# Attention loop of a graph network: how TensorE signals, and when results are taken out

## The chip, the core and the metric

One core of a Trainium2 chip runs the whole program in one launch. The metric is device time in microseconds from first to last instruction, with what the launch adds around it; the engines are TensorE (PE, with its weight loads as PEld), VectorE (DVE), ScalarE (ACT), GpSimd (POOL) and SyncE (SP, which here only issues DMAs).

## The reference

Four graph layers, each on a layer-normalised input with a residual, over 3125 nodes of 128 features and 100,000 edges sorted by destination. The change lies in the third layer, attention per feature over the edges that end in a node:

```python
f_src = feat @ W_src.T + b_src; f_dst = feat @ W_dst.T + b_dst; f_v = feat @ W_v.T + b_v
a = f_src[src] + f_dst[dst]
e = where(a >= 0, a, 0.2 * a)
ex = exp(e - segment_max(e, dst)[dst])
sa = ex / segment_sum(ex, dst)[dst]
rst = segment_sum(f_v[src] * sa, dst)
```

## The kernel before

The attention layer walks the sorted edges in 196 chunks of 512 edges (four tiles of 128), features on the partitions and edges along the free axis. Each engine has its own loop over the chunks, unrolled by four, and the loops are held together by semaphores alone. A maximum that restarts at each segment is kept by a scan, and numerator and denominator by two more scans that rescale where the maximum grows. A chunk c goes through these steps:

- **GpSimd** (L627, called at L692) gathers 128 rows of source and value features for each of the four tiles into `G`, one of four slots. It may refill a slot when TensorE has read both halves (`ga` and `gv` of the chunk four back).
- **SyncE** loads the rows of destination features, the cut mask and the segment ordinals (L531, L519, L522), four chunks ahead, behind `dif`; and stores the result (L540) of the chunk two back, behind `ev`.
- **TensorE, `front`** (L1026, L1027): transposes the gathered source rows into a PSUM bank and adds the destination rows by a one-hot product with `HM`; the last of these matmuls signals `ga`. It is done one chunk ahead of what follows.
- **ScalarE, `fifth`** (L1352) waits for `ga` and makes the 0.8 part of the leaky slope; it signals `ge`.
- **TensorE, `lift`** (L1032) waits for `ge`, adds that part to the bank and signals `leaky`.
- **VectorE, scan** (L2103) waits for `leaky` and runs the maximum into `RB`; it signals `gfront`. Every second chunk a copy of the last column goes ahead of it (L2101), behind `dif`.
- **TensorE, dif** (L1057, L1058) waits for `gfront`, subtracts the maximum from the bank and signals `dif`; the same bank pair is then lifted for the next chunk.
- **TensorE, `values`** (L715) transposes the gathered values into PSUM and signals `gv`.
- **ScalarE** (L1370 to L1374) waits for `dif`, splits the difference by sign and takes both exponentials; L1371 signals `gx`, which the front two chunks on waits for, as it uses the same bank, and L1374 signals `gp`.
- **VectorE, one chunk later**: `weighted` (L2075, behind `gp` and `gv`), `denominator` (L2083, behind `back` of two chunks before), `heads` for two chunks on (L2065, makes `HM`), `numerator` (L2088).
- **TensorE, `turn_back`** (L715) transposes numerator and denominator of chunk c-2 into two PSUM banks and signals `back`; **ScalarE, `take_out`** (L1359, twice) copies them into `OSF`, behind `back` and the store that used the buffer before, and signals `ev`.

Each of TensorE's five signals is hung on the last matmul of its step, as in

```python
last.then_inc(ga, 1)
```

In TensorE's queue the order is front(c+1), dif(c), lift(c+1), values(c+1), turn_back(c-2); in ScalarE's fifth(c+1), L1370 to L1374 of c, take_out(c-2). Early in the kernel GpSimd scatters edge weights to the DRAM matrix `adj_d` (L637), with sums that TensorE makes (L773, read by VectorE at L1775).

## Time and profile before

| | |
|---|---|
| median of 3 runs | 3936.92 us (3899.82 to 3944.93) |
| profiled execution, its own time | 3942.17 us |
| span of the profiled execution | 3940.4 us |
| busy, share of the span | PE 56%, PEld 35%, DVE 44%, ACT 26%, POOL 41% |
| mean granted TensorE clock | 0.744 |
| DMA | 732.57 MB, 186 GB/s over the span |

Busy shares are means over stages with different limits, and a matmul's end is modelled, so a row's end on PE is an estimate. "Remote" as the end of a wait means that the profile has no instruction for the signal; "issue" means that it shows nothing to wait for. A group's idle time is that of its engine just before it.

### The profile page before, as it was taken

Reading aid. Unit: us, or ns where it says so; the run is one execution under the profiler, and the core shown is the slowest. Engines: PE = TensorE matmul, PEld = TensorE weight load, DVE = VectorE, ACT = ScalarE, POOL = GpSimd, SP = SyncE. Lnnn points to the kernel's source line nnn. Section 1 sums busy time; section 2 is a strip of 40 time slices with the busy share of each in tenths; the row PEclk is TensorE's granted clock in tenths of the full one; section 3 lists DMA queues with packets and bytes.
Section 4 is the critical chain, followed back from the end, with each engine's and each line's share of the span. In section 5 each row is a group of like instructions: output and inputs, shape, how many; then the busy total and the mean of one; then the engine's idle time right before and its main releaser. Section 6 shows DMA issues by size and latency. Waiting matters only on the chain.

```text
span 3940.4 us, 37099 instructions
## 1 busy us (share of the span) xinstructions
PE 2213.0 (56%) x11354; PEld 1383.6 (35%) x11508; DVE 1741.0 (44%) x2705; ACT 1016.8 (26%) x1883; POOL 1612.4 (41%) x1664
## 2 busy tenths in 40 slices
PE   3111111101114666778999577677777777777589
PEld 2000000000011223454545355555555555555445
DVE  6111211212144223333534366666666666666553
ACT  0000000000002322201211255455445555545430
POOL 3666766666760000002001555455555555555400
PEclk7555555555556778788999788888888888888789
DMA  9999400000015987853287577777777777777524
GB/s 387 368 332 367 171 2 1 2 1 2 1 26 209 391 299 281 277 149 95 101 289 228 152 211 210 203 207 207 204 197 218 207 214 207 211 207 207 168 90 138
DMA packets 511172, 732.57 MB, mean 186 GB/s; under 512 B 70774, under 2 KB 366641, under 8 KB 511076
## 3 DMA queue, kind: packets, MB, share of 16 engines
q1 hardware_dynamic: 439512, 617.11, 47.6%
q0 software_dynamic: 65680, 109.05, 10.7%
q10 hardware_dynamic: 5884, 5.21, 0.4%
q8 instruction: 50, 0.82, 0.1%
q14 instruction: 46, 0.38, 0.0%
HBM read 402.27 MB, written 328.90 MB: 186 GB/s over the span
## 4 chain that ended last, share of the span: by engine, by line
PE 36%; another core or an unknown queue 30%; DVE 9%; issue 8%; DMA 8%; ACT 8%; SPq 0%; ACTq 0%; POOL 0%; DVEq 0%
PE PS L715 8%; DMA G<-adj_d 7%; PE PS L1032 5%; PE PS L1002 4%; PE PS L1011 4%; PE PS L1027 3%; DVE V L1767 2%; PE PS L1057 2%; PE PS L855 2%; ACT M L1352 2%; ACT OSF L1359 1%; DVE V L1768 1%; PE PS L1026 1%; PE PS L1125 1%
## 5 line engine op out<-in xcount | busy, mean ns | idle before, releaser
L627 POOL DMA_INDIRECT G<-tab_sv,src_e x784 | 768.2, 980 | 704.0 <-PE PS L715 470.9
L637 POOL DMA_INDIRECT adj_d<-D,place x782 | 760.5, 973 | 406.9 <-issue 237.0
L771 PE MATMUL PS<-G,V 128*128 128x4 bf16 x391 | 41.8, 171 | 906.4 <-issue 572.6
L1032 PE MATMUL PS<-M,ident 128*128 128x512 f32 x392 | 280.4, 805 | 421.5 <-ACT M L1352 339.1
L771 PEld LDWEIGHTS PS<-G,V 128*128 128x128 bf16 x391 | 33.7, 104 | 992.8 <-issue 624.3
L2103 DVE TENSOR_TENSOR_SCAN RB<-mring,RB,PS 128x512 f32<-128x512 bf16 x196 | 250.8, 1279 | 218.3 <-PE PS L1032 209.9
L1775 DVE TENSOR_REDUCE D<-PS 128x8 f32<-128x24 f32 x98 | 17.5, 179 | 725.7 <-remote 660.9
L2083 DVE TENSOR_TENSOR_SCAN HTx<-PS,HTx,D 128x512 f32<-128x512 f32 x196 | 251.1, 1281 | 136.6 <-remote 89.4
L1359 ACT ACTIVATE OSF<-PS 128x512 f32<-128x512 f32 x392 | 212.4, 593 | 342.4 <-PE PS L715 172.1
L1027 PE MATMUL PS<-VT 128*128 128x128 f32 x1568 | 289.9, 287 | 0.0
L627 POOL DMA_INDIRECT wlast<-wsum_d,last_i x25 | 23.8, 952 | 612.4 <-DVE last_i L2016 605.1
L1437 ACT ACTIVATE bg<-PS 128x512 bf16<-128x512 f32 x2 | 1.2, 597 | 1046.1 <-PE PS L817 1045.7
L1032 PEld LDWEIGHTS PS<-M,ident 128*128 128x128 f32 x392 | 80.1, 233 | 513.7 <-ACT M L1352 404.7
L1027 PEld LDWEIGHTS PS<-VT 128*128 128x128 f32 x1568 | 256.5, 206 | 0.0
L2088 DVE TENSOR_TENSOR_SCAN ST<-PS,ST,M 128x512 f32<-128x512 f32 x196 | 250.2, 1277 | 0.0
L1026 PE MATMUL PS<-ident,G 128*128 128x128 f32 x784 | 226.7, 289 | 18.2 <-DMA G<-tab_sv,src_e 13.8
L1352 ACT ACTIVATE M<-PS 128x512 f32<-128x512 f32 x196 | 117.2, 598 | 359.8 <-remote 296.3
L1057 PE MATMUL PS<-RB,nident 128*128 128x512 f32 x392 | 202.8, 599 | 4.2 <-DVE RB L2103 3.8
L1767 DVE TENSOR_TENSOR V<-PS,G 128x1024 bf16<-128x1024 f32 x98 | 119.2, 1217 | 139.2 <-remote 103.3
L715 PEld LDWEIGHTS PS<-ident,G 128*128 128x128 f32 x784 | 128.0, 176 | 148.9 <-issue 147.6
L678 POOL DMA_INDIRECT run_d<-AH,head_i x25 | 24.1, 962 | 358.1 <-ACT AH L1574 352.6
L1469 ACT ACTIVATE X<-G 128x512 f32<-128x512 f32 (+1 forms) x151 | 98.2, 665 | 225.6 <-DMA G<-adj_d 225.6
(423 smaller groups left out, 4693.1 us busy)
## 6 DMA issues: line engine op xcount, KB each, us to landing
frac_d<-OSF SPq DMA_DIRECT2D x196, 512.0 KB
adj_d<-RB SPq DMA_DIRECT2D x7, 12800.0 KB, 43.3
G<-adj_d SPq DMA_DIRECT2D x161, 512.0 KB
run_d<-RB SPq DMA_DIRECT2D x4, 12992.0 KB
VT<-run_d SPq DMA_DIRECT2D x196, 256.0 KB
wts_d<-X SPq DMA_DIRECT2D x149, 256.0 KB, 6.4
mring<-cut_d SPq DMA_DIRECT2D x196, 128.0 KB
HTx<-seg_d SPq DMA_DIRECT2D x196, 128.0 KB
```

The costliest lines, as they stand in the source:

```text
L627: pool.indirect_dma_start(dest, None, table, bass.IndirectOffsetOnAxis(ap=idx, axis=0)).then_inc(done, 16)
L637: pool.indirect_dma_start(adj_d, bass.IndirectOffsetOnAxis(ap=place[:, 2 * w + k:2 * w + k + 1], axis=0), pay[:, w, k, :], None).then_inc( ...
L715: last = nc.tensor.transpose(PS[:, bank, k * P:(k + 1) * P], b, ident[:, :])
L1026: nc.tensor.matmul(o, G[:, h, k, 0:F], ident[:, :], is_transpose=True, start=k == 0, stop=False, skip_group_check=True)
L1027: last = nc.tensor.matmul(o, GZ[:, h, k, :], HM[:, q, k * P:(k + 1) * P], start=False, stop=False, skip_group_check=True)
L1032: nc.tensor.matmul(PS[:, q, :], ident[:, :], Ee[:, q, :], start=False, stop=True, skip_group_check=True).then_inc(leaky, 1)
L1057: nc.tensor.matmul(PS[:, q, :], nident[:, :], RB[:, q * CE:(q + 1) * CE], start=False, stop=False, skip_group_check=True)
L1359: last = nc.scalar.activation(OSF[:, q, :, o:o + F], PS[:, b, :].rearrange("p (k f) -> p k f", f=F), ACT.Copy)
L1767: v.tensor_tensor(T[:, 0:n * WIN].rearrange("p (w e) -> p w e", e=WIN), rows, keys[:, :, 0, :].to_broadcast([P, n, WIN]), ALU.is_equal)
L2083: v.tensor_tensor_scan(DN[:, q, :], PS[:, 4 + q, :], D01[:, q, CE:2 * CE], DN[:, 1 - q, CE - 1:CE], ALU.mult, ALU.add).then_inc(gback, 1)
L2088: v.tensor_tensor_scan(ST[:, q, :], PS[:, 4 + q, :], NV[:, q, :], ST[:, 1 - q, CE - 1:CE], ALU.mult, ALU.add).then_inc(gback, 1)
L2103: v.tensor_tensor_scan(RB[:, e0 + 1:e0 + CE + 1], mring[:, h, :], PS[:, q, :], RB[:, e0:e0 + 1], ALU.add, ALU.max).then_inc(gfront, 1)
```

## The change

TensorE's five semaphores `ga`, `leaky`, `dif`, `gv`, `back` go. In their place it runs two drains a chunk, instructions that end when the engine is empty, and these signal: `fronts` after the front, which also stands for the turn-back ahead of it, and `difs` after dif, values and lift, which now come in this order (before: dif, lift, values). ScalarE's `fifth` and `take_out` and VectorE's `denominator` wait for `fronts`; everything that waited for `leaky`, `dif`, `gv`, and GpSimd's gathers, wait for `difs`. ScalarE takes out chunk c-3 (before: c-2), right after `fifth` and ahead of the exponentials (before: behind them), and SyncE stores c-3. VectorE runs `heads` ahead of `weighted` (before: between denominator and numerator). VectorE's copy at L2101 loses its own wait.

```diff
@@ -546,10 +543,10 @@
                     for h in range(R):
                         c = i * R + h
                         if not last:
-                            sp.wait_ge(dif, c + 1)
+                            sp.wait_ge(difs, c + 2)
                             load(h, c + R)
-                        if not (first and h < 2):
-                            store(h % 2, c - 2)
+                        if not (first and h < 3):
+                            store(1 - h % 2, c - 3)
                 body(0, True, False)
                 sp.wait_ge(tfg, 16 * EB)
                 for b in range(1, EB):
@@ -558,7 +555,7 @@
                 with nc.Fori(1, IT - 1, engines=(sp.engine,), head_slot={sp.engine: 0}) as i:
                     body(i, False, False)
                 body(IT - 1, False, True)
-                for c in (NC - 2, NC - 1):
+                for c in (NC - 3, NC - 2, NC - 1):
                     store(c % 2, c)
 
 
@@ -685,8 +682,7 @@
                 for c in range(NC):
                     h = c % R
                     if c >= R:
-                        pool.wait_ge(ga, c - R + 1)
-                        pool.wait_ge(gv, c - R + 1)
+                        pool.wait_ge(difs, c - R + 1)
                     for k in range(CT):
                         t = c * CT + k
                         rows_of(G[:, h, k, :], tab_sv, src_n[:, t:t + 1], ggath[h])
@@ -1024,52 +1020,58 @@
                     for k in range(CT):
                         o = PS[:, q, k * P:(k + 1) * P]
                         nc.tensor.matmul(o, G[:, h, k, 0:F], ident[:, :], is_transpose=True, start=k == 0, stop=False, skip_group_check=True)
-                        last = nc.tensor.matmul(o, GZ[:, h, k, :], HM[:, q, k * P:(k + 1) * P], start=False, stop=False, skip_group_check=True)
-                    last.then_inc(ga, 1)
+                        nc.tensor.matmul(o, GZ[:, h, k, :], HM[:, q, k * P:(k + 1) * P], start=False, stop=False, skip_group_check=True)
+                    pe.drain().then_inc(fronts, 1)
 
                 def lift(q, c):
                     pe.wait_ge(ge, c + 1)
-                    nc.tensor.matmul(PS[:, q, :], ident[:, :], Ee[:, q, :], start=False, stop=True, skip_group_check=True).then_inc(leaky, 1)
+                    nc.tensor.matmul(PS[:, q, :], ident[:, :], Ee[:, q, :], start=False, stop=True, skip_group_check=True)
 
                 def values(h, c, young):
 
                     q = h % 2
                     if not young:
                         pe.wait_ge(gback, GB * (c - 2) + 1)
-                    turn4(6 + q, [G[:, h, k, F:2 * F] for k in range(CT)]).then_inc(gv, 1)
+                    turn4(6 + q, [G[:, h, k, F:2 * F] for k in range(CT)])
 
                 def turn_back(q, c, young):
                     pe.wait_ge(gback, GB * c + GB)
                     if not (young and q == 0):
                         pe.wait_ge(ev, c)
                     turn4(2, [ST[:, q, k * P:(k + 1) * P] for k in range(CT)])
-                    turn4(3, [DN[:, q, k * P:(k + 1) * P] for k in range(CT)]).then_inc(back, 1)
+                    turn4(3, [DN[:, q, k * P:(k + 1) * P] for k in range(CT)])
 
                 def body(i, first, final):
                     for h in range(R):
                         c, q = i * R + h, h % 2
                         if not (final and h == R - 1):
                             front(i + (h + 1) // R, (h + 1) % R, c + 1, first and h < 1)
+                        else:
+                            pe.drain().then_inc(fronts, 1)
 
                         pe.wait_ge(gfront, GF * c + 1)
                         if q == 0:
                             pe.wait_ge(carried, i * (R // 2) + h // 2 + 1)
                         nc.tensor.matmul(PS[:, q, :], nident[:, :], RB[:, q * CE:(q + 1) * CE], start=False, stop=False, skip_group_check=True)
-                        nc.tensor.matmul(PS[:, q, :], nidentb[:, :], mring[:, h, :], start=False, stop=True, skip_group_check=True).then_inc(dif, 1)
+                        nc.tensor.matmul(PS[:, q, :], nidentb[:, :], mring[:, h, :], start=False, stop=True, skip_group_check=True)
                         if not (final and h == R - 1):
+                            values((h + 1) % R, c + 1, first and h < 1)
                             lift(1 - q, c + 1)
-                            values((h + 1) % R, c + 1, first and h < 1)
+                        pe.drain().then_inc(difs, 1)
                         if not (first and h < 2):
                             turn_back(q, c - 2, first)
                 front(0, 0, 0, True)
+                values(0, 0, True)
                 lift(0, 0)
-                values(0, 0, True)
+                pe.drain().then_inc(difs, 1)
                 body(0, True, False)
                 with nc.Fori(1, IT - 1, engines=(pe.engine,), head_slot={pe.engine: 0}) as i:
                     body(i, False, False)
                 body(IT - 1, False, True)
+                pe.drain().then_inc(fronts, 1)
                 for c in (NC - 2, NC - 1):
                     turn_back(c % 2, c, False)
+                    pe.drain().then_inc(fronts, 1)
 
             st = {"mm": 0, "gr": 0, "inv": 0, "tv": 0}
 
@@ -1346,25 +1348,28 @@
             def att_pass():
                 def fifth(q, c, young):
 
-                    act.wait_ge(ga, c + 1)
+                    act.wait_ge(fronts, c + 1)
                     if not young:
-                        act.wait_ge(leaky, c - 1)
+                        act.wait_ge(difs, c - 1)
                     nc.scalar.activation(Ee[:, q, :], PS[:, q, :], ACT.Relu, scale=-0.8).then_inc(ge, 1)
 
                 def take_out(q, c, k):
-                    act.wait_ge(back, c + 1)
+                    act.wait_ge(fronts, c + 5)
                     if k is not None:
                         act.wait_ge(odma[q], 16 * k)
                     for b, o in ((2, 0), (3, F)):
                         last = nc.scalar.activation(OSF[:, q, :, o:o + F], PS[:, b, :].rearrange("p (k f) -> p k f", f=F), ACT.Copy)
                     last.then_inc(ev, 1)
 
-                def body(i, first, final):
+                def body(i, young, final):
+                    first = young and i == 0
                     for h in range(R):
                         c, q = i * R + h, h % 2
                         if not (final and h == R - 1):
                             fifth(1 - q, c + 1, first and h < 1)
-                        act.wait_ge(dif, c + 1)
+                        if not (first and h < 3):
+                            take_out(1 - q, c - 3, None if young and c < 5 else i * 2 + (h - 3) // 2)
+                        act.wait_ge(difs, c + 2)
                         if not (first and h < 2):
                             act.wait_ge(gback, GB * (c - 2) + GB)
                         nc.scalar.activation(D01[:, q, CE:2 * CE], PS[:, q, :], ACT.Relu, scale=-1.0)
@@ -1372,17 +1377,14 @@
                         act.wait_ge(gx, c + 1)
                         nc.scalar.activation(D01[:, q, CE:2 * CE], D01[:, q, CE:2 * CE], ACT.Exp, scale=-1.0)
                         nc.scalar.activation(PS[:, 4 + q, :], PS[:, 4 + q, :], ACT.Exp, scale=-1.0).then_inc(gp, 1)
-                        if first and h >= 2:
-                            take_out(q, c - 2, None)
-                        elif not first:
-                            take_out(q, c - 2, i * 2 + h // 2 - 1)
                 fifth(0, 0, True)
                 body(0, True, False)
-                with nc.Fori(1, IT - 1, engines=(act.engine,), head_slot={act.engine: 0}) as i:
+                body(1, True, False)
+                with nc.Fori(2, IT - 1, engines=(act.engine,), head_slot={act.engine: 0}) as i:
                     body(i, False, False)
                 body(IT - 1, False, True)
-                for c in (NC - 2, NC - 1):
-                    take_out(c % 2, c, NC // 2 - 1)
+                for c in (NC - 3, NC - 2, NC - 1):
+                    take_out(c % 2, c, c // 2)
 
             for t in range(2):
                 o = t * 13
@@ -2071,13 +2073,13 @@
 
                     q = h % 2
                     dve.wait_ge(gp, c + 1)
-                    dve.wait_ge(gv, c + 1)
+                    dve.wait_ge(difs, c + 1)
                     v.tensor_tensor(NV[:, q, :], D01[:, q, CE:2 * CE], PS[:, 6 + q, :], ALU.mult).then_inc(gback, 1)
 
                 def denominator(h, c, young, chunk0):
                     q = h % 2
                     if not young:
-                        dve.wait_ge(back, c - 1)
+                        dve.wait_ge(fronts, c + 3)
                     if not chunk0:
                         dve.wait_ge(gback, GB * c)
                     v.tensor_tensor_scan(DN[:, q, :], PS[:, 4 + q, :], D01[:, q, CE:2 * CE], DN[:, 1 - q, CE - 1:CE], ALU.mult, ALU.add).then_inc(gback, 1)
@@ -2093,21 +2095,17 @@
                     for h in range(R):
                         c, q, hb = i * R + h, h % 2, (h - 1) % R
                         has_back = not (first and h < 1)
-                        dve.wait_ge(leaky, c + 1)
+                        dve.wait_ge(difs, c + 1)
                         e0 = q * CE
                         if q == 0:
-                            if not (first and h == 0):
-                                dve.wait_ge(dif, c)
                             v.tensor_copy(RB[:, 0:1], RB[:, 2 * CE:2 * CE + 1]).then_inc(carried, 1)
                             dve.wait_ge(carried, i * (R // 2) + h // 2 + 1)
                         v.tensor_tensor_scan(RB[:, e0 + 1:e0 + CE + 1], mring[:, h, :], PS[:, q, :], RB[:, e0:e0 + 1], ALU.add, ALU.max).then_inc(gfront, 1)
-                        if has_back:
-                            weighted(hb, c - 1)
-                        if has_back:
-                            denominator(hb, c - 1, first and h < 3, first and h < 2)
                         if not (final and h >= 2):
                             heads(i + (h + 2) // R, (h + 2) % R, c + 2)
                         if has_back:
+                            weighted(hb, c - 1)
+                            denominator(hb, c - 1, first and h < 3, first and h < 2)
                             numerator(hb, c - 1)
                 heads(0, 0, 0)
                 heads(0, 1, 1)
```

## Rows read from the trace of the kernel before

**Rows 1.** Windows, attention loop: from:to, length, busy us per engine, clock, DMA share, GB/s.
```profile
2231.00:3726.00 1495.00, 1079.40 (x5552) 790.05 (x5649) 976.91 (x1074) 749.58 (x1370) 768.45 (x784) 0.84 0.73 205
```

**Rows 2.** Groups, 2231 to 3727 us: count | busy, mean ns | idle before, releasers.
```profile
L627 POOL DMA_INDIRECT G<-tab_sv,src_e x764 | 749.2, 981 | 697.2 <-PE PS L715 470.9 <-issue 213.2 <-PE PS L1027 10.7
...
L1352 ACT ACTIVATE M<-PS 128x512 f32<-128x512 f32 x195 | 116.6, 598 | 344.3 <-remote 296.3 <-PE PS L1027 25.8 <-issue 20.7
...
L1032 PEld LDWEIGHTS PS<-M,ident 128*128 128x128 f32 x390 | 79.6, 233 | 512.7 <-ACT M L1352 404.7 <-issue 105.7
```

**Rows 3.** View of line 1352: what ended ScalarE's idle time before it (us, times).
```profile
  remote: 296.3, 79
```

**Rows 4.** Timeline, 2800 to 2826 us: start, length, engine, line, operation, [idle before <-releaser].
```profile
2807.31 0.39 PE L1027 MATMUL PS<-VT 128*128 128x128 f32 x2
...
2807.54 1.02 PE L1057 MATMUL PS<-RB,nident 128*128 128x512 f32 x2
...
2807.74 0.60 ACT L1352 ACTIVATE M<-PS 128x512 f32<-128x512 f32 x1 [0.55 <-issue]
...
2808.61 1.02 PE L1032 MATMUL PS<-M,ident 128*128 128x512 f32 x2
2808.91 0.60 ACT L1370 ACTIVATE D<-PS 128x512 f32<-128x512 f32 x1 [0.57 <-PE PS L1058]
...
2809.47 0.60 PE L715 MATMUL PS<-ident,G 128*128 128x128 f32 x4
...
2809.67 1.28 DVE L2103 TENSOR_TENSOR_SCAN RB<-mring,RB,PS 128x512 f32<-128x512 bf16 x1 [0.41 <-PE PS L1032]
...
2809.91 0.60 PE L715 MATMUL PS<-ident,ST 128*128 128x128 f32 x4
...
2810.56 0.58 ACT L1374 ACTIVATE PS<-PS 128x512 f32<-128x512 f32 x1
...
2810.78 0.27 PE L1026 MATMUL PS<-ident,G 128*128 128x128 f32 x1
...
2810.83 0.94 POOL L627 DMA_INDIRECT G<-tab_sv,src_e  x1 [0.69 <-PE PS L715]
...
2811.18 0.69 DVE L2075 TENSOR_TENSOR M<-D,PS 128x512 f32<-128x512 f32 x1 [0.22 <-ACT PS L1374]
...
2811.80 1.28 DVE L2083 TENSOR_TENSOR_SCAN HTx<-PS,HTx,D 128x512 f32<-128x512 f32 x1
...
2811.89 0.39 PE L1027 MATMUL PS<-VT 128*128 128x128 f32 x2
...
2812.11 1.02 PE L1057 MATMUL PS<-RB,nident 128*128 128x512 f32 x2
...
2813.00 0.67 DVE L2065 TENSOR_TENSOR VT<-HTx,head_e 128x512 f32<-128x512 bf16 x1
...
2813.59 1.28 DVE L2088 TENSOR_TENSOR_SCAN ST<-PS,ST,M 128x512 f32<-128x512 f32 x1
2814.79 0.95 POOL L627 DMA_INDIRECT G<-tab_sv,src_e  x1 [0.30 <-issue]
2816.81 0.60 ACT L1352 ACTIVATE M<-PS 128x512 f32<-128x512 f32 x1 [3.92 <-remote]
...
2817.46 2.08 PE L1032 MATMUL PS<-M,ident 128*128 128x512 f32 x2 [4.32 <-ACT M L1352]
```

**Rows 5.** Timeline, 500 to 545 us, while GpSimd scatters: a matmul and its reader.
```profile
523.85 0.17 PE L773 MATMUL PS<-G,V 128*128 128x4 bf16 x1
...
535.74 0.18 DVE L1775 TENSOR_REDUCE D<-PS 128x8 f32<-128x24 f32 x1 [12.26 <-remote]
```

**Rows 6.** View of line 78, TensorE's closing drain: ns min/median/max, first and last start.
```profile
L78 PEldq DRAIN  x1: 1428/1428/1428, 3935.6 to 3935.6; - x1
```

**Rows 7.** Timeline, 3935.5 to 3940.4 us: TensorE's last matmul.
```profile
3936.76 0.22 PE L1293 MATMUL PS<-bq,onesb 96*128 96x128 bf16 x1
```

**Rows 8.** DMA issues: out<-in, queue, count, KB each, median us to landing.
```profile
cnt_d<-OSF SPq DMA_DIRECT2D x16, 512.0 KB, 6.3
```

More of the change, by code:

```diff
@@ L316, in build @@
         carried = sem("carried")
-        leaky = sem("leaky")
-        back = sem("back")
         ev = sem("ev")
         odma = [sem(f"odma{q}") for q in range(2)]
-        ga = sem("ga")
-        gv = sem("gv")
+        fronts = sem("fronts")
         ge = sem("ge")
@@ L328, in build @@
         hm = sem("hm")
-        dif = sem("dif")
+        difs = sem("difs")
         segm = sem("segm")
```

## The prediction

> **What bounds the kernel now.** I read the page first for the shares, then the stretches, the groups of the longest stretch, and its instructions in order of time. No engine is busy more than about half of the span, so no engine's total is the bound; the stage that holds the change has to be read for its waits.
>
> The attention loop runs from 2231 to 3726 us: 1495 us of the span's 3940.4 for 196 chunks, 7.63 us a chunk [rows 1]. In it TensorE is busy 1079 us, VectorE 977, GpSimd 768, ScalarE 750, the DMA engines 0.73: again nothing is full. The groups say who waits [rows 2]: the first activation of a chunk, L1352 (`fifth`), starts late by 344 us, 296 of it behind "remote", a signal that the profile can't give to an instruction; TensorE's L1032 (`lift`) then waits 405 us for that same activation. The line's own view counts these waits: 79, in 196 chunks [rows 3].
>
> The timeline of two neighbouring chunks shows it [rows 4]. In the prompt chunk the front's last matmuls (L1027) end at 2807.31 + 0.39 = 2807.70, and L1352, which waits for their signal `ga`, starts at 2807.74, 0.04 us later. In the next chunk they end at 2811.89 + 0.39 = 2812.28, and L1352 starts at 2816.81, 4.53 us later, after 3.92 us idle. Its other wait (`leaky`, two lifts back) was over long before. TensorE can't help itself: after the dif matmuls its next one, `lift`, waits for L1352. Lost with it is clock: the lift pair takes 1.02 us in the prompt chunk, and 2.08 us after the stall, as at the lower of the two clock levels (1.2 against 2.4 GHz), and the granted mean of the loop is 0.84 [rows 1, 4].
>
> What holds the signal? VectorE is done at 2814.87; after that only GpSimd and DMAs work: GpSimd issues the chunk's four gathers (first start 2810.83, last end 2815.74), and the signal comes 1.07 us after the last. The same is seen where GpSimd scatters early in the kernel: a matmul ending at 524.02 is followed by its reader, L1775, at 535.74, 11.7 us later [rows 5]. Other engines' signals pass in that time: ScalarE's L1374 ends at 2811.14, inside the first gather, and VectorE's L2075 starts at 2811.18 [rows 4]. So what is late is a signal hung on a matmul while GpSimd issues indirect DMAs, in part of the chunks; why, no row says.
>
> **The change, part by part.** Let T be the time at which a chunk's second drain signals.
>
> *Five matmul signals become two drains.* The price of a drain is an emptied TensorE. Matmuls now overlap: the front's last ends 0.17 us after the next L1057 has started, the lift's last 0.16 us after the transposes that follow it have started [rows 4]. The one drain of TensorE that the trace shows, at the end of the kernel, ends at 3935.6 + 1.43 = 3937.03, the last matmul at 3936.98: 0.05 us of its own [rows 6, 7]. After it the next weights no longer load under a matmul: at most the 0.23 us mean of L1032's loads, at least 0 [rows 2]; I take 0.12, about a load at full clock. So 0.16 + 0.05 + 0.12 = 0.33 us a drain, with 0.21 as the low end and, as the high one, the row's whole 1.43 us [rows 6], which was mostly waiting for queued matmuls.
>
> TensorE's chunk at full clock, from L1057 to L1057, is 2812.11 - 2807.54 = 4.57 us: dif 1.07, lift 0.86, values 0.44, turn-back 0.87, front 1.33 [rows 4]. With two drains: 5.23.
>
> *One signal now comes later.* `difs` stands for four signals, and comes behind values, lift and drain, 0.44 + 0.86 + 0.33 = 1.63 us after dif. Behind it wait ScalarE's L1370, VectorE's next scan, SyncE's three loads and GpSimd's gathers. The loads and gathers are for chunks three or four ahead and have the room. ScalarE has not: L1370 starts at about T + 0.13 (an estimate: three of the 0.04 us steps from a signal to its reader, for the three waits ahead of it), L1371 ends two 0.60 us activations later, T + 1.33 at most (I take 1.22, since activations overlap a little), and the next front waits for that. TensorE gets there at T + 0.12 + 0.87 = T + 0.99 and sees the signal 0.04 us after it is sent, at T + 1.26. So it waits 0.27 us: 5.50 a chunk.
>
> *VectorE's order changes.* `heads` moves ahead of `weighted`, to where VectorE waits for L1374 (T + 2.36: 2.23 us from L1370's start to L1374's end). From there weighted 0.62, denominator 1.20, numerator 1.28 [rows 4] end at T + 5.5. So VectorE is level with TensorE, and the move costs nothing while L1374 is that late; without that cover it would still only be the same 0.59 us in another place.
>
> *Evacuation and store a chunk later.* ScalarE takes out c-3 right after `fifth`, two activations of the size of L1370's 0.60 us, in the 2.8 us before T that it would wait anyway; there it no longer stands behind L1374. In its queue L1370 stands behind it, so a late take-out or a store not landed holds the chunk. SyncE issues the store of c-3 after the loads, with its data long there. A store of the same size, also out of OSF, lands in 6.3 us [rows 8]; the buffer comes round some 7.5 us after issue, so it is free, with about 1 us of room.
>
> *Others.* GpSimd needs 4 x (0.98 + 0.30) = 5.12 us a chunk [rows 2, 4]: below 5.5, but it will now be nearly always issuing, while fronts signals. The DMA share would be 0.73 x 7.63 / 5.9 = 0.94, which includes waiting inside bursts: a reason to add. L1032's loads also wait 106 us for nothing that is shown [rows 2], 0.54 us a chunk; I keep 0.4 of it, since part may be the late signal under another name.
>
> **The sum.** 5.50 + 0.4 = 5.9 us a chunk, if a drain's signal is prompt. 196 x 5.9 = 1156 us against 1495: 339 less. The profiled execution took 3942 us with what lies around its span, 5 more than the median of the runs (3937), so 3942 - 339 - 5 = 3598, say **3600**. Ends: drains at 0.21 and no allowance, about 5.3, give 3480; drains at twice my value and the whole 0.54, 4.57 + 1.32 + 0.27 + 0.54 = 6.7, give 3755.
>
> **Rivals.** *The drain is held as the matmul was* (slower). The place is `fronts`, in the midst of GpSimd's batch in every chunk, where now 79 of 196 are hit. Held until 1.07 us after the batch of 4.91, it comes at T + 6.1. If only the signal is late: + fifth 0.60, lift 0.86, drain 0.33 = 7.9, or 3990. If the drain itself doesn't end, dif, values, lift and drain come after it: 6.1 + 1.07 + 0.44 + 0.86 + 0.33 = 8.8, or 196 x 8.8 - 1495 = 230 more: 4170, and with a lift at half clock (1.05 more) 4370. It decides once a drain is held over 7.63 - 5.9 = 1.7 us a chunk. For it: no row shows a drain of TensorE while GpSimd issues, and if what is late is the matmul's real completion, a drain must wait it out. Against it: other engines' signals pass, and the prompt chunk shows a matmul signalling in 0.04 us, so neither array nor receiver is blocked as such.
>
> The row on this: 4.53 us from a matmul's end to its reader, 0.04 in the chunk before [rows 4]. The Trainium skill, "PSUM — Partial Sum Buffer", section "Engine vs sequencer instructions", says that an increment on the matmul itself fires on its completion, and that a drain waits until the engine is fully idle. By that rule a late signal would be a late completion, there would be nothing for drains to save, and this rival's 4170 would hold; the trace has the reader 4.5 us behind the modelled end, which can't tell the two apart.
>
> *Prompt drains that are dear* (no change): at 1.43 us each, 4.57 + 2.86 + 0.27 = 7.7 us a chunk, 3950. Against it: the 0.05 us tail of that drain.
>
> **How the numbers follow.** Forecast 0.70, dear drains 0.09, held drains 0.21. About 2% (79 us) can be told from no change, so faster means under 3858, slower over 4016. All of the forecast's range is faster, dear drains are the same, held drains nearly all slower: 0.70, 0.09, 0.21. The forecast's own range is 3480 to 3755; to leave out no more than 2 in 10 it must reach over the dear drains, 3985.
>
> **What would show it.** Right: L1352's "remote" idle gone, the granted clock near 1.0 in the loop, the loop 1040 to 1310 us long, drains that end within 0.1 us of the last matmul. GpSimd's wait for TensorE small, VectorE and TensorE near 90% busy. Wrong by the held drain: TensorE stands between L1027 and L1057 in every chunk until about 1 us after the fourth gather. Wrong by size: L1026 waiting for L1371 well over 0.3 us, L1359 for stores, or drains of over 1 us.

## The result, and the profile after

The changed kernel takes 3784.43 us (median of 10 runs, 3768.12 to 3804.28), the kernel before on the same chip 3915.63 us (10 runs): a ratio of 0.9655, 95% interval 0.9621 to 0.9688. Its profiled execution took 3789.19 us (span 3787.5), mean granted clock 0.787. Forecast were 3600 us and a range of 3480 to 3985. The sign held. The time lies in that range only because the range had been stretched over a rival: the forecast's own ends, 3480 and 3755, were missed. Only 131 us of the 337 forecast against the median came, so the size was wrong.

The attention loop answers to [rows 1]; the columns are the same.

```profile
2231.00:3580.00 1349.00, 1035.86 (x5597) 675.89 (x5695) 999.95 (x1081) 742.87 (x1375) 819.58 (x801) 0.97 0.74 229
```

1349 us are 6.88 us a chunk, against 7.63 before and 5.9 in the forecast; 1040 to 1310 us for the loop were to show the forecast right. The granted clock rose from 0.84 to 0.97, as forecast. The groups of the loop answer to [rows 2, 3]: count | busy, mean ns | idle before, releasers.

```profile
L624 POOL DMA_INDIRECT G<-tab_sv,src_e x784 | 803.9, 1025 | 492.4 <-PEq L1060 288.1 <-issue 204.4
L2085 DVE TENSOR_TENSOR_SCAN HTx<-PS,HTx,D 128x512 f32<-128x512 f32 x196 | 251.4, 1283 | 163.8 <-PEq L1024 161.1 <-DVE M L2077 1.2 <-issue 1.2
...
L1022 PE MATMUL PS<-ident,G 128*128 128x128 f32 x784 | 220.8, 282 | 19.4 <-DMA G<-tab_sv,src_e 13.7 <-issue 3.0 <-ACT PS L1376 2.6
L1361 ACT ACTIVATE OSF<-PS 128x512 f32<-128x512 f32 x392 | 212.2, 599 | 5.2 <-PEq L1074 4.3 <-DMA frac_d<-OSF 0.9
...
L2077 DVE TENSOR_TENSOR M<-D,PS 128x512 f32<-128x512 f32 x196 | 134.7, 687 | 78.4 <-ACT PS L1379 71.5 <-issue 6.9
...
L1354 ACT ACTIVATE M<-PS 128x512 f32<-128x512 f32 x196 | 117.0, 597 | 327.3 <-PEq L1024 315.0 <-issue 12.2
...
L1055 PEld LDWEIGHTS PS<-RB,nident 128*128 128x128 f32 x392 | 59.1, 190 | 260.7 <-issue 260.4 <-DVE RB L2103 0.3
```

`fifth` (now L1354) no longer waits for "remote": it waits for the front's drain, L1024, and about as long in all, 327 us. New is the wait of the dif's first weights, L1055, right behind that drain: 260.7 us, 1.33 us a chunk, in which TensorE waits for its own drain. The lift's weights (L1028), which waited 512.7 us, wait no more. The view of each drain's line gives its duration (ns, smallest, median, largest) and who waited for it, in us and times. The duration begins when the drain is taken up, before the matmuls ahead of it have ended, so its end is what counts.

```profile
L1024 PEldq DRAIN  x196: 1334/2432/25557, 2222.2 to 3558.0; - x196
...
  ACT M L1354: 317.5, 183
  DVE HTx L2085: 161.1, 176
```

```profile
L1060 PEldq DRAIN  x196: 1150/2170/4585, 2250.6 to 3563.7; - x196
...
  POOL G L624: 288.1, 165
  ACT D L1375: 248.7, 169
```

How late a drain ends is read from the timeline, answering to [rows 4]: start, length, engine, line, operation, idle time before.

```profile
2800.64 1.39 POOL L624 DMA_INDIRECT G<-tab_sv,src_e  x1 [0.30 <-issue]
...
2801.61 0.39 PE L1023 MATMUL PS<-VT 128*128 128x128 f32 x2
2802.33 0.95 POOL L624 DMA_INDIRECT G<-tab_sv,src_e  x1 [0.30 <-issue]
2803.05 0.60 ACT L1354 ACTIVATE M<-PS 128x512 f32<-128x512 f32 x1 [1.57 <-PEq L1024]
...
2803.30 0.30 PEld L1055 LDWEIGHTS PS<-RB,nident 128*128 128x128 f32 x2 [1.50 <-issue]
...
2804.92 1.02 PE L1028 MATMUL PS<-M,ident 128*128 128x512 f32 x2
2806.00 1.28 DVE L2103 TENSOR_TENSOR_SCAN RB<-mring,RB,PS 128x512 f32<-128x512 bf16 x1 [0.40 <-PEq L1060]
...
2815.03 0.39 PE L1023 MATMUL PS<-VT 128*128 128x128 f32 x2
...
2815.87 0.30 PEld L1055 LDWEIGHTS PS<-RB,nident 128*128 128x128 f32 x2 [0.65 <-issue]
```

The front's last matmuls end at 2802.00; its drain lets `fifth` start at 2803.05 and the next weights at 2803.30. Two chunks on, the same pair ends at 2815.42, and the weights load 0.45 us later. The second drain is prompt: lift ends at 2805.94, the scan starts at 2806.00. Over all 196 chunks the front's drain ends 0.99 us behind the modelled end of the last matmul on the mean (in steps near 0.25, 1.0 and 1.75), the second one 0.08 us. Below, "late" means the time from the modelled end of the last front matmul to the start of `fifth`, taken over the 196 chunks of a trace: mean 2.35 us before, 1.04 after.

### The profile page after: what moved, and what is told of

It is laid out like the page before. It is cut to its first block, busy times and chain, and to the rows that moved or that the text cites. A ratio compares the mean times of both kernels' runs of the same rounds, so it can differ in the third digit from the quotient of the medians.

```text
span 3787.5 us, 37153 instructions
## 1 busy us (share of the span) xinstructions
PE 2166.6 (57%) x11354; PEld 1265.5 (33%) x11508; DVE 1758.2 (46%) x2705; ACT 1007.2 (27%) x1883; POOL 1643.1 (43%) x1664
## 4 chain that ended last, share of the span: by engine, by line
issue 21%; another core or an unknown queue 19%; PE 19%; PEld 15%; DVE 10%; DMA 8%; PEldq 5%; ACT 3%; SPq 0%; POOL 0%; ACTq 0%; DVEq 0%
DMA G<-adj_d 7%; PEld PS L711 6%; PEld PS L1023 5%; PE PS L998 5%; PE PS L1007 4%; PEldq L1060 3%; DVE V L1769 2%; PE PS L851 2%; PEld PS L1022 2%; DVE V L1770 1%; PEld PS L1055 1%; PEld PS L1028 1%; PE PS L711 1%; PE PS L1127 1%
## 5 line engine op out<-in xcount | busy, mean ns | idle before, releaser
L624 POOL DMA_INDIRECT G<-tab_sv,src_e x784 | 803.9, 1025 | 492.4 <-PEq L1060 288.1
L1055 PE MATMUL PS<-RB,nident 128*128 128x512 f32 x392 | 224.8, 656 | 224.2 <-issue 223.9
L1023 PE MATMUL PS<-VT 128*128 128x128 f32 x1568 | 274.6, 277 | 0.0
L1023 PEld LDWEIGHTS PS<-VT 128*128 128x128 f32 x1568 | 244.9, 196 | 0.0
L1028 PE MATMUL PS<-M,ident 128*128 128x512 f32 x392 | 206.9, 610 | 0.0
L1354 ACT ACTIVATE M<-PS 128x512 f32<-128x512 f32 x196 | 117.0, 597 | 327.3 <-PEq L1024 315.0
L1375 ACT ACTIVATE D<-PS 128x512 f32<-128x512 f32 x196 | 117.1, 597 | 284.8 <-PEq L1060 248.7
L2077 DVE TENSOR_TENSOR M<-D,PS 128x512 f32<-128x512 f32 x196 | 134.7, 687 | 78.4 <-ACT PS L1379 71.5
L711 PE MATMUL PS<-ident,ST 128*128 128x128 f32 x784 | 124.7, 282 | 78.2 <-issue 74.1
```

Of the source, the lines that this page charges most:

```text
L624: pool.indirect_dma_start(dest, None, table, bass.IndirectOffsetOnAxis(ap=idx, axis=0)).then_inc(done, 16)
L711: last = nc.tensor.transpose(PS[:, bank, k * P:(k + 1) * P], b, ident[:, :])
L1023: nc.tensor.matmul(o, GZ[:, h, k, :], HM[:, q, k * P:(k + 1) * P], start=False, stop=False, skip_group_check=True)
L1028: nc.tensor.matmul(PS[:, q, :], ident[:, :], Ee[:, q, :], start=False, stop=True, skip_group_check=True)
L1055: nc.tensor.matmul(PS[:, q, :], nident[:, :], RB[:, q * CE:(q + 1) * CE], start=False, stop=False, skip_group_check=True)
```

## The experiments

All ratios are to runs of the kernel before on the same chip; it took 3875 to 3916 us on the chips used, so a time in us is best compared by its ratio. Theory 1: a matmul's signal is late because GpSimd issues indirect gathers. Theory 2, a rival added later: signals queue behind each other. Theories 3 and 4 came from the results and are told where they begin.

**e1, e2: both kernels without gathers.** From the fifth chunk on the gathers are left out; SyncE loads fixed rows of the table into the same tiles.

```
-  for k in range(CT):
+  for k in range(CT if c < R else 0):          # GpSimd
+  sp.dma_start(G[:, h, :, :], tab_sv[h * CE:(h + 1) * CE, :]...).then_inc(gld[h], 16)
```

> The kernel before, with the gathers of chunks 4 to 195 left out: SyncE loads four fixed blocks of 128 table rows by a plain DMA of the same 512 KB a chunk in their place, so the output is not the reference's. Theory 1 (a signal of TensorE is held while GpSimd issues indirect DMAs): L1352's wait for a signal without an instruction (296 us) is gone, the granted clock of the loop rises from 0.84 to near 1.0, and a chunk takes 5.3 to 5.7 us instead of 7.63: 3440 to 3600 us in all. Rival (the signal is held by DMA traffic, or by TensorE's own idling, whoever issues): the waits stay, 3850 to 3950 us.

> The changed kernel, with the gathers of chunks 4 to 195 left out and the same plain loads of 512 KB by SyncE in their place, so the output is not the reference's. Theory 1: the drain behind the front, whose end comes 0.99 us at mean behind the modelled end of the last matmul, comes down to the 0.02 to 0.25 us of the other drain; a chunk takes 5.7 to 6.1 us instead of 6.88: 3550 to 3640 us. Rival (a drain behind a front costs about 1 us by itself): the 0.99 us stays, 3740 to 3800 us. Against the kernel before with the same loads it then shows what two drains cost where nothing holds a signal: theory 1 has it slower by 0.3 to 0.6 us a chunk, 60 to 120 us.

e1: 3457.82 us, 0.8856 (0.8826 to 0.8886), chunk 5.17 us, `fifth` 0.04 us behind the front at the median. e2: 3587.83 us, 0.9196 (0.9161 to 0.9232), chunk 5.83 us, both drains end 0.02 us behind their matmuls at the median. So the stall is GpSimd's gathers, and not the traffic; and without them the change costs 130 us (60 to 120 were expected), or 0.66 us a chunk, where the prediction had 5.9 us for the chunk and twice 0.33 for the drains. The dif's first weights, which wait for the front's drain, wait 101.4 us in all without the gathers and 260.7 with them:

```profile
L1057 PEld LDWEIGHTS PS<-RB,nident 128*128 128x128 f32 x392 | 58.7, 189 | 101.4 <-issue 101.1 <-DVE RB L2105 0.3
```

The gathers cost 3911 - 3458 = 453 us before, 2.31 us a chunk, where the mean lateness was 2.35. With the change they cost 0.9655 - 0.9196 = 0.0459 of 3911, 180 us or 0.92 us a chunk, against a mean of 1.04. The change pays 130 us to save some 270. That lateness and cost are so near each other holds for these two kernels and is no rule: e18, below, is late by 1.60 us on the mean and faster than the change.

**e12: gathers left out, but GpSimd still issues.** It issues as many plain DMAs of fixed rows.

```
-  rows_of(G[:, h, k, :], tab_sv, src_n[:, t:t + 1], ggath[h])
+  pool.dma_start(G[:, h, k, :], tab_sv[(h * CT + k) * P:(h * CT + k + 1) * P, :]).then_inc(ggath[h], 16)   # c >= R
```

> The kernel before with the gathers of chunks 4 and later left out: GpSimd still issues as many DMAs of as many bytes into the same tiles, but plain ones of fixed table rows, with no list of indices. If the hold on TensorE's signals comes with any DMA that GpSimd issues: 0.98 to 1.02, and the front's last signal stays late by more than 1 us on the mean. If it comes with the indirect ones alone (their descriptors are written by GpSimd's own program): 0.87 to 0.91, as with the loads issued by SyncE (0.8856), and the front's signal is late by under 0.1 us.

3435.95 us, 0.8795 (0.8765 to 0.8825). `fifth` starts 0.04 us behind the front in nine chunks of ten, and over 1 us behind it in seven of 196. One row for GpSimd's DMAs and the queues of the page (packets, MB):

```profile
L695 POOL DMA_DIRECT2D G<-tab_sv x768 | 406.9, 537 | 534.0 <-PE PS L718 510.2 <-issue 23.8
```

```profile
q0 software_dynamic: 65680, 109.05, 9.7%
```

The queue carries as many packets and bytes as with gathers. Of the two kinds, the indirect one makes signals late; it is also the longer, 0.95 to 1.0 us of GpSimd each against 0.54. That any long GpSimd instruction would do, e13 speaks against, below: there a signal passes in the midst of a fill of 1.45 us.

**e3, e5, e6, e7: which signal is given how.** e3 and e7 give the front's signal by its last matmul, e6 the second one, e5 both; e7 also hangs an unheeded signal on the turn-back.

```
-  pe.drain().then_inc(fronts, 1)               # e3, e5, e7
+  last.then_inc(fronts, 1)
-  lift(1 - q, c + 1); pe.drain().then_inc(difs, 1)      # e5, e6
+  lift(1 - q, c + 1).then_inc(difs, 1)
+  turn4(3, [...]).then_inc(extra, 1)           # e7
```

> The changed kernel, with the first drain taken back alone: fronts is signalled by the front's last matmul, all order, waits and the second drain as changed. Theory 1 (the drain escapes most of the hold that a matmul's signal suffers): GpSimd's batch now runs under every front, so the signal is held until about 1 us after it in most chunks, 7.6 to 8.9 us a chunk, 3920 to 4180 us. Rival (the gain came from the new order and from fewer signals, and the drain only costs its emptying): 0.3 to 1.0 us a chunk less than changed, 3590 to 3730 us.

> The changed kernel without drains in the loop: fronts on the front's last matmul, difs on the lift's, so two matmul signals a chunk; order and waits as changed. Theory 2 (what the change gains is that fewer signals fall under GpSimd's batch: signals held there pass one after the other, so before, the front's signal stood behind the turn-back's; the drains themselves only cost): difs comes when GpSimd is nearly done and passes at once, the front's signal is held by 1.5 us at mean as in the run with that signal alone, and without the second emptying a chunk takes 6.2 to 6.6 us: 3650 to 3740 us. Rival (the second drain is needed, a matmul's signal there would be held): 3790 us or more.

> The changed kernel with only the second drain taken back: difs on the lift's last matmul, fronts by its drain. Both theories of the hold have GpSimd idle there in most chunks. Theory 2: the emptying saved, about 0.3 us a chunk, 3700 to 3750 us. Rival (a matmul's signal is held where a drain's isn't): 3790 us or more.

> The run with fronts on the front's last matmul (3784 us), with one more matmul signal a chunk, on the turn-back's last matmul, that nobody waits for; nothing else differs. Theory 2: held signals queue, and the front's, 1.3 us behind it, stands behind the new one: its hold grows from 1.5 us at mean to 2.3 or more as in the kernel before, 3880 to 4050 us. Rival (each signal is held on its own, by the moment in which it comes): 3770 to 3800 us.

e3: 3783.81 us, 0.9677 (0.9643 to 0.9710), late by 1.52 us; both expectations missed: the first drain by itself neither gains nor loses. e5: 3773.95 us, 0.9748 (0.9717 to 0.9780), 1.45 us, between its two expectations, and 0.9% behind the change. e6: 3812.57 us, 0.9840 (0.9812 to 0.9868), in its rival's range and 1.9% behind the change: without the second drain alone, more than half of the gain is gone. Its front drain ends 1.12 us late on the mean, over 3.38 in one chunk of twenty: a drain can be late like a signal. e7: 3749.75 us, 0.9659 (0.9614 to 0.9704), below both expectations in us: one signal more changes nothing against e3, and theory 2 falls.

**e4, e8: the batch split.** GpSimd waits for a front signal between its second and third gather, in the changed kernel (e4) and in e5's (e8).

```
   for k in range(CT):
+      if c >= R and k == 2:
+          pool.wait_ge(fronts, c - R + 2)
```

> The changed kernel, with GpSimd's batch of four gathers in two halves: two behind difs as now, two behind fronts of the next front. Same work, same output. Theory 1 (it is the issuing in that moment that holds the drain): each half lasts about 2.6 us and is over when the next drain comes, 2.8 us after; the 0.99 us at fronts falls to 0.02 to 0.3, the drain at difs stays at 0.02 to 0.3, a chunk takes 5.8 to 6.2 us, 3570 to 3660 us. Rival (the hold outlasts the issuing, as the matmul signal's did by 1.07 us, or is tied to the gathers in flight): both drains are held by 0.5 to 1 us, 3780 us or more.

> The changed kernel without drains in the loop (two matmul signals) and with GpSimd's batch in two halves, two gathers behind difs and two behind the next fronts. Same work, same output. Theory 2: both signals come in a pause of GpSimd, holds stay under 0.6 us, which dif and values hide, and no emptying is paid: 5.3 to 5.8 us a chunk, 3480 to 3590 us. Rival (matmul signals need longer than the pause that a half batch leaves, and the drain is what makes it short): 3680 us or more.

3682.12 us, 0.9418 (0.9388 to 0.9448), and 3643.86 us, 0.9419 (0.9391 to 0.9448), both between their two expectations: with the gathers paced like this, drains or not makes no difference, and 2.4% of the changed kernel's time goes. In e4 the front's drain still ends 0.56 us late on the mean. In e8 nearly every chunk's signal comes 0.7 to 0.9 us after the second gather of a half batch ends.

**e9, e10, e11, e17: parts of the change alone.** Theory 3: of what is gained without drains, evacuating a chunk later earns most. e9 has that part; e10 the other (values ahead of the lift, one signal for dif, lift and value); e11 the front's drain alone; e17 is e10 with its front's and its merged signal given by drains. That is the change but for two things: the later evacuation with what hangs on it, and VectorE's `heads`, which stays behind the denominator in e9, e10 and e17 (the expectation of e17 forgets it). No run moves `heads` alone.

```
-  act.wait_ge(back, c + 1)                     # e9: take_out(c-3) behind fifth, store(c-3)
+  act.wait_ge(ga, c + 5)
-  ....then_inc(dif, 1); lift(1 - q, c + 1); values(...)    # e10: leaky, gv go too
+  values(...); last = lift(1 - q, c + 1); last.then_inc(difs, 1)
-  last.then_inc(ga, 1)                         # e11, e17
+  pe.drain().then_inc(ga, 1)
-  last.then_inc(difs, 1)                       # e17
+  pe.drain().then_inc(difs, 1)
```

> The kernel before with one part of the change: a chunk is evacuated and stored a chunk later, and its turn-back has no signal of its own any more (its readers wait for the next front's signal). Everything else is as before: matmul signals, values behind the lift, a signal each for difference, value and lift; two drains stand only behind the last chunks, where no front follows. Theory 3 (of the 2.5% that the change gives without its drains, this part earns most, since the fifth transpose no longer waits for an evacuation that waits for the turn-back's held signal): ratio to the kernel before 0.970 to 0.985, 3790 to 3860 us, and the idle time ahead of the take-out for the turn-back, 342 us in the loop before, is under 40 us. Rival (values ahead of the lift and the merged signal earn it): 0.995 to 1.010, the wait only moves to the fifth transpose's other partner.

> The kernel before with the other part: values are transposed ahead of the lift, and one signal on the lift's last matmul takes the place of the three of difference, lift and value. The front's signal, the turn-back's, the evacuation and the stores are as before. Theory 3: 0.99 to 1.02, 3870 to 3990 us, and the idle time ahead of the take-out stays above 250 us. Rival: 0.975 to 0.985, 3810 to 3860 us.

> The kernel before with nothing but the front's signal given by a drain in place of the last front matmul. If a drain is held for less time than a matmul's signal (mean 0.99 us behind the last front matmul with the change, against 2.35 us for the signal before): 0.960 to 0.985, 3750 to 3860 us. If what a drain saves on the hold it pays by emptying the array: 0.995 to 1.010. If the hold of this signal is only handed on to the turn-back's, which still is a matmul's: 0.985 to 1.000, with the idle time ahead of the take-out over 342 us.

> The kernel of e10 (values ahead of the lift, one signal for difference, value and lift; turn-back signal, evacuation and stores as before; ratio 0.9407), with its two remaining signals ahead of the turn-back given by drains, as in the change. The difference to the change is then the evacuation alone. If the drains are on the path at what they cost without gathers (0.66 us a chunk): chunk 6.6 to 6.9 us, ratio 0.965 to 0.985, 3780 to 3860 us, and the change's distance to e10 is its drains. If GpSimd's batch and pause (4.7 us and 1.3) set the chunk and cover the drains: 6.0 to 6.4 us, 0.935 to 0.955, and the distance comes from the later evacuation.

e9: 3909.43 us, 0.9993 (0.9959 to 1.0027). e10: 3678.78 us, 0.9407 (0.9377 to 0.9437). Theory 3 falls: the later evacuation alone earns nothing, and the other part alone more than the whole change, beyond both its expectations. e11: 4030.45 us, 1.0313 (1.0280 to 1.0346): slower than all its expectations; the drain is as late as the signal was (2.29 us on the mean), and now TensorE stands too. e17: 3927.86 us, 1.0035 (1.0001 to 1.0070): the drains, its one difference to e10, take back all that e10 gained, outside both expectations. With the later evacuation and the moved `heads` on top it is the change's 0.9655; but added to e10 without drains, these two make e5 and lose (0.9748). The parts don't add.

Why e10 gains is in its groups and its timeline.

```profile
L627 POOL DMA_INDIRECT G<-tab_sv,src_e x784 | 748.6, 955 | 459.9 <-PE PS L1031 274.5 <-issue 184.4 <-DMA tab_sv<-G 1.0
...
L1359 ACT ACTIVATE OSF<-PS 128x512 f32<-128x512 f32 x392 | 207.8, 580 | 19.0 <-remote 14.7 <-PE PS L714 4.2
...
L1352 ACT ACTIVATE M<-PS 128x512 f32<-128x512 f32 x196 | 117.0, 597 | 73.8 <-remote 54.7 <-PE PS L1026 16.3 <-issue 2.8
```

```profile
2801.50 0.95 POOL L627 DMA_INDIRECT G<-tab_sv,src_e  x1 [0.30 <-issue]
...
2803.78 0.94 POOL L627 DMA_INDIRECT G<-tab_sv,src_e  x1 [1.33 <-PE PS L1031]
...
2805.99 0.39 PE L1026 MATMUL PS<-VT 128*128 128x128 f32 x2
...
2806.75 0.60 ACT L1352 ACTIVATE M<-PS 128x512 f32<-128x512 f32 x1
2807.03 0.41 SPq L540 DMA_DIRECT2D frac_d<-OSF  x1
...
2807.53 0.95 POOL L627 DMA_INDIRECT G<-tab_sv,src_e  x1 [0.30 <-issue]
...
2809.82 0.95 POOL L627 DMA_INDIRECT G<-tab_sv,src_e  x1 [1.34 <-PE PS L1031]
```

Each batch waits for the lift's signal, so 1.33 us lie between two batches, in nearly every chunk; the front ends 2.60 us after its batch's start, with the third gather under way and the fourth to come, and `fifth` is not held (it starts 0.37 us later, behind ScalarE's own work). In the kernel before, 100 of 196 fronts end in the first 3.6 us of a run of gathers (a run ends where GpSimd issues none for 1.07 us; both limits were fitted to this trace), and none of these is late by over 1 us; 88 end later in a run, and 95% of those are, 4.99 us at the median. e9 has 9% and 97% in the two classes, e5 5% and 84%.

e17 is not explained by this. GpSimd pauses for 1.07 us or more before over nine in ten of its batches too, and its fronts end at the same place in the batch; but half of the drains end over 1 us late:

```profile
2842.59 0.94 POOL L627 DMA_INDIRECT G<-tab_sv,src_e  x1 [1.36 <-PEq L1061]
...
2844.81 0.39 PE L1026 MATMUL PS<-VT 128*128 128x128 f32 x2
...
2846.34 0.95 POOL L627 DMA_INDIRECT G<-tab_sv,src_e  x1 [0.30 <-issue]
...
2848.31 0.60 ACT L1353 ACTIVATE M<-PS 128x512 f32<-128x512 f32 x1 [2.64 <-PEq L1027]
2848.33 0.50 PEld L1056 LDWEIGHTS PS<-RB,nident 128*128 128x128 f32 x2 [3.33 <-issue]
```

The front ends at 2845.20, 2.61 us into a batch that comes 1.36 us after the one before; the batch ends at 2847.29, and the drain lets ScalarE and TensorE go on at 2848.31. A late signal holds ScalarE; a late drain holds TensorE with it.

Of the fronts that end in the first 3.6 us of a run, these shares are late by over 1 us: none before and in e10, 1% in e6, 4% in e14, 5% in e5 and e11, 9% in e9; but 21% in e7, 49% in e3 and in the change, 51% in e17. The last four are the kernels with the second drain and without a pause or a split put in. The change and e6, and e3 and e5, differ by the second drain alone. So with that drain in the loop, though it ends 0.02 us behind its own matmul at the median, a front is late early in a run as well; why, no run shows. What it gives in exchange is seen in the change against e6: 32 fronts end deep in a run, not 100.

**e13, e14, e18, e15, e16: a pause on GpSimd.** Theory 4: a signal is late only where it comes deep in a run of gathers; what matters is a pause between batches, not TensorE's code. (For the kernels with the second drain, the shares above already speak against it.) A fill of an unused tile behind each batch makes one, in the kernel before (e13, e14, e18), in the changed one (e15) and in e5's (e16).

```
+  pool.wait_ge(cst2, 8 + c - R)                # c >= R; own fills in order
+  pool.memset(pad[:, :], 0.0).then_inc(cst2, 1)      # 1600 columns; e14 128, e18 1180
```

> The kernel before with one instruction more for each chunk, on GpSimd: behind the four gathers of a chunk it fills a scratch tile of 128 x 1600 f32 (about 1.3 us, from 202 ns at 128 columns and 105 ns at one), so that two batches never follow each other with less than about 1.6 us between. TensorE's code and every signal stay as they are. Theory 4 (a signal of TensorE is late only if it comes more than about 4 us into a run of gathers without a pause of 1.07 us, so late signals need two batches that run together): the front's last signal is late by under 0.7 us on the mean, against 2.35 before, the chunk falls from 7.68 to 6.4 to 6.9 us, ratio 0.93 to 0.965, 3640 to 3780 us. Rival (what decides is which and how many signals TensorE sends): more work on GpSimd and nothing else, 0.995 to 1.03.

> The same with a tile of 128 x 128 (0.2 us), so that the pause between two batches is about 0.5 us. Theory 4: under 1.07 us it does not end a run, 0.985 to 1.015, the front's signal late by 2 us or more on the mean. If any shift of the batches against TensorE's signals does it: 0.94 to 0.97, as with the long pause.

> As e13, the kernel before with a fill on GpSimd behind each batch, but of 128 x 1180 (1.10 us, by 222 ns at 128 columns and 1452 at 1600), so that the pause between two batches is 1.2 us, just above 1.07. If a pause over 1.07 us ends a run: GpSimd's period falls from 6.29 us to 5.95 to 6.15, ratio 0.93 to 0.95. If the pause must be longer, runs join again: chunk over 6.6 us and ratio over 0.965.

> The changed kernel with the long pause on GpSimd (128 x 1600) behind each batch. Theory 4: the front's drain ends under 0.5 us behind its last matmul on the mean (0.99 with the change alone), the chunk takes 6.2 to 6.6 us against 6.75, ratio to the kernel before 0.925 to 0.955, 3620 to 3740 us. Rival (a drain beside gathers costs 1 us wherever they stand): 0.965 or more.

> The change without its drains (both signals given by the matmul behind which they stand, 0.9748 by itself) with the long pause on GpSimd. Theory 4: the signal that was late by 3.7 us in every second or third chunk is late by under 0.5 us on the mean, the chunk takes 6.0 to 6.4 us against 6.74, ratio 0.92 to 0.95, 3600 to 3720 us, as good as the best so far or better. Rival (late evacuation itself costs the 3.4% by which this version is behind the merged signal alone): 0.97 or more.

e13: 3689.98 us, 0.9515 (0.9475 to 0.9555). e14, with some 0.4 us between batches: 3859.58 us, 0.9952 (0.9922 to 0.9982). e18: 3666.83 us, 0.9389 (0.9353 to 0.9426). One instruction more on GpSimd, TensorE untouched, gives 6.1%, against 3.4% for the change, if the pause is 1.26 us, and next to nothing at 0.4. e15: 3728.22 us, 0.9607 (0.9568 to 0.9647), between its two expectations and hardly to be told from the change's 0.9655; e16: 3693.96 us, 0.9522 (0.9478 to 0.9566), just past theory 4's end and far from the rival's. In e13, e15, e16 and e18 GpSimd waits next to nothing for TensorE, so its own batch and fill set the chunk.

In one point theory 4 missed: signals are not prompt in e13. The timeline shows a chunk.

```profile
2802.02 0.39 PE L1031 MATMUL PS<-VT 128*128 128x128 f32 x2
2802.36 0.95 POOL L628 DMA_INDIRECT G<-tab_sv,src_e  x1 [0.30 <-issue]
2803.30 1.45 POOL L696 MEMSET pad<- 128x1600 f32 x1
2804.31 0.60 ACT L1356 ACTIVATE M<-PS 128x512 f32<-128x512 f32 x1 [2.01 <-remote]
2804.92 0.95 POOL L628 DMA_INDIRECT G<-tab_sv,src_e  x1 [0.16 <-issue]
```

The front ends at 2802.41 beside the batch's fourth gather and `fifth` starts 1.0 us after that gather, while the fill still runs: 1.71 us late on the mean, where under 0.7 was expected. But lateness is bounded by one batch (1.98 us or less in 95 of 100 chunks, where it was 5 us and more in every fifth), and the chunk, 6.29 us, is GpSimd's own period. So the gain is shown; that signals become prompt is not.

e18 and e10 are the fastest here that leave no gathers out (0.9389 and 0.9407), with e4 and e8 level (0.9418 and 0.9419). In e18 and e10 GpSimd's four gathers, 1.25 us apart, and its pause come to about the chunk's 6.1 us (median 6.08 and 6.05). In e18 GpSimd is the next bound. In e10 its pause is a wait for the lift (274.5 us), so what bounds e10 is not shown.

## Why the prediction was wrong in size

- **What bounds the kernel**: right. Without the gathers and their late signals 453 us go (e1), and the signals are late by GpSimd's indirect DMAs (e12); the clock went with the stall, 0.84 to 0.97.
- **The sum without lateness**: right as a whole, 5.83 us a chunk in e2 against 5.9, but by luck, as two misses cancel. The chunk without stalls is 5.17 us (e1) and not the 4.57 of one prompt chunk, and order and drains together add 0.66, not 0.66 for the drains and 0.67 for the rest.
- **The failing step is the price of a drain**, "0.05 us of its own", taken from the closing drain [rows 6, 7], where GpSimd issues no gathers. For the front's drain it is 0.99 us with the gathers and 0.02 at the median without (e2), and TensorE's wait behind it 260.7 us against 101.4. The excess of 0.94 over 196 chunks is 184 us, and 3784 - 3600 is 184; that they meet so closely is luck, but e2 puts the cost of the gathers in the changed kernel at 180 us. The condition "if a drain's signal is prompt" stood over the sum and did not hold: a drain was to end within 0.1 us of the last matmul.
- **The rival of the held drain** had the right place and mechanism and the wrong measure: it had the drain wait until 1.07 us after the batch, in every chunk. Some chunks of e11 (2.29 us on the mean, 1.0313) and e17 (1.43 us, 1.0035) show about that; in the changed kernel the drain waits 0.99 us on the mean, below the 1.7 from which it would have turned the sign. The prediction had no rule for when a signal is late, only that it is so "in part of the chunks", and so could not tell which of the two its own order would give.
- The Trainium skill ("PSUM — Partial Sum Buffer", section "Engine vs sequencer instructions") says that a drain waits until the engine is idle. The drains of e2, 0.02 us behind the last matmul, agree; those that end 3 us behind it in e6 and e17 agree only if the matmuls themselves complete that late, which no row shows. The prediction drew from it that drains would have nothing to save if a late signal is a late completion. e11 is as that reading has it (`fifth` late by 2.39 us on the mean, against 2.35 before). e10 and e17 are not: at the same place in the batch, `fifth` starts 0.37 us after e10's front at the median, and over 1 us after e17's in half of the chunks.
- **Smaller steps**: the front's wait for `gx` was put at 0.27 us a chunk, and is 2.6 us in all; `weighted` waits 71.5 us for L1379, so VectorE was about level with its partners, as forecast; the take-out waits 5.2 us, 0.9 of it for stores, so the store has its room. None of them makes up 184 us.

**Open.** The mechanism: why indirect DMAs of GpSimd make TensorE's signals late, while other engines' signals were seen to pass, no row says. The pause that ends a run lies between 0.4 us (e14) and 1.26 (e18), in the kernel before. The rule of runs is incomplete: it fails for the kernels with the second drain; and the changed kernel's late drains mostly end about 1 us after a lengthened gather in mid-run (2800.64 + 1.39 = 2802.03, `fifth` at 2803.05), earlier than the rule would have it. Why the later evacuation, with `heads` moved, helps with drains and hurts without was not tried further, nor which of the two does it. That e10 gains by its pause is argued from its timeline and from e18, not shown by taking the pause away; e17 has the pause and gains nothing.

## What to carry to other kernels

Where one engine's signals are late because of another's instructions, try first to change the pace of that other engine: a pause of 1.26 us on GpSimd between batches of gathers, with nothing else touched, gave more than the rework of TensorE's signals. On top of that rework a longer pause gave next to nothing (e15), so its worth has to be timed in each kernel. A wait or drain must be priced from a row where the neighbour that makes signals late is at work; the closing drain of a kernel is the wrong row. And parts that shift the phase between two engines don't add up, so each has to be timed alone and together.

## What was not expected of the hardware

- A matmul's signal that meets GpSimd's indirect gathers deep in a run is late by 5 us (median in the kernel before); as many plain DMAs from GpSimd, with the same packets and bytes, leave it at 0.04 us (median in e12).
- It passes 1.0 us after the end of the last gather before a pause in e13, 0.7 to 0.9 us after it in e8, and, in the kernel before, is prompt (0.43 us or less) if it comes in the first 3.6 us of a run.
- A drain is late by the gathers too (3.11 us in e17's timeline) and stops TensorE's queue for that time. With the second drain in the loop, a front's signal or drain is over 1 us late early in a run as well, in 49% of the cases in e3 and the change, where without that drain alone it is 5% and 1% (e5, e6).
